# Third layer's feed-forward: second product with tokens as the stationary side, added to h straight from PSUM

## The edit

The second product takes 96 tokens of one image as the stationary side and all 256 columns of W2 as the moving side, so that its result has tokens on partitions. VectorE multiplies it by the share, a scalar for each partition, and adds it to h directly from PSUM; it takes the layer norm's statistics of each pair of images in the same loop. The product of the share and b2 is added to h beforehand. The share no longer goes through a transpose and DRAM, and the boundary behind this stage neither turns yT back nor adds nor takes statistics.

```diff
@@ boundary @@
-            for i in range(IMAGES if made is None and first is None else 0):
+            for i in range(IMAGES if made is None and first is None and not added else 0):
...
-            for i in range(IMAGES if made is None else 0):
+            for i in range(IMAGES if made is None and not added else 0):
...
-            dve.wait_ge(core.h_ready.sem, core.h_ready.value(0, IMAGES))
-            nc.vector.bn_stats(core.stats[:, IMAGES - 1, :], h[:, IMAGES - 1, :]).then_inc(core.stats_ready.sem, 1)
...
+            if not added:
+                dve.wait_ge(core.h_ready.sem, core.h_ready.value(0, IMAGES))
+                nc.vector.bn_stats(core.stats[:, IMAGES - 1, :], h[:, IMAGES - 1, :]).then_inc(core.stats_ready.sem, 1)
...
@@ gelu_expert @@
+    PAIRS = 2
+    RING = 4
...
-    share = sb("expert_share", [P, TOKENS])
+    share = sb("expert_share", [R, IMAGES])
...
-        @block.sync
-        def _(sp):
-            shares_out(sp)
-            sp.dma_start(share[:, :], scratch[EXPERTS - 1:EXPERTS, :].broadcast_to([P, TOKENS])).then_inc(S.w_in[1].sem, 16)
...
             def down(t):
                 pe.wait_ge(S.hid_ready.sem, S.hid_ready.value(0, (t + 1) * JOBS))
-                pe.wait_ge(S.part_made.sem, S.part_made.value(0, t - 1))
-                for m in range(DK):
-                    for k in range(HK):
-                        last = nc.tensor.matmul(ps[:, 4 + 2 * (t % 2) + m, 0:CT], w2[:, k, m * P:(m + 1) * P],
-                                                hid[:, t % 2, k, :], start=k == 0, stop=k == HK - 1)
-                last.then_inc(S.out_ready.sem, 1)
+                for j in range(PAIRS):
+                    n = t * PAIRS + j
+                    if n >= RING:
+                        pe.wait_ge(S.part_made.sem, S.part_made.value(0, n - RING + 1))
+                    for b in range(2):
+                        i = 2 * j + b
+                        for k in range(HK):
+                            last = nc.tensor.matmul(ps[0:R, 4 + n % RING, b * D:(b + 1) * D], hid[:, t % 2, k, i * R:(i + 1) * R],
+                                                    w2[:, k, :], start=k == 0, stop=k == HK - 1)
+                    last.then_inc(S.out_ready.sem, 1)
...
                 if t == 0:
-                    turned_shares(pe)
-                    pe.wait_ge(S.rank_ready.sem, S.rank_ready.value(0, 2))
+                    pe.wait_ge(S.rank_ready.sem, S.rank_ready.value(0, 1))
...
             prepare(dve)
-            choices(dve)
-            dve.wait_ge(S.w_in[1].sem, S.w_in[1].value(0, 16))
-            for t in range(CHUNKS):
-                dve.wait_ge(S.out_ready.sem, S.out_ready.value(0, t + 1))
-                for m in range(DK):
-                    nc.vector.scalar_tensor_tensor(S.yT[:, m, tokens(t)], ps[:, 4 + 2 * (t % 2) + m, 0:CT], bias(core, "b2", m),
-                                                   share[:, tokens(t)], ALU.add, ALU.mult)
+            probs = choices(dve)
+            dve.drain()
+            nc.vector.tensor_copy(share[:, :], probs[:, :, EXPERTS - 1])
+            dve.drain()
+            dve.sem_inc(S.rank_ready.sem, 1)
+            for i in range(IMAGES):
+                nc.vector.scalar_tensor_tensor(S.h[:, i, :], row(core, "b2", R), share[:, i:i + 1], S.h[:, i, :], ALU.mult, ALU.add)
+            dve.drain()
+            for n in range(PAIRS * CHUNKS):
+                dve.wait_ge(S.out_ready.sem, S.out_ready.value(0, n + 1))
+                for b in range(2):
+                    i = 2 * n + b
+                    nc.vector.scalar_tensor_tensor(S.h[:, i, :], ps[0:R, 4 + n % RING, b * D:(b + 1) * D], share[:, i:i + 1], S.h[:, i, :],
+                                                   ALU.mult, ALU.add)
                 dve.drain()
                 dve.sem_inc(S.part_made.sem, 1)
+                for i in (2 * n, 2 * n + 1):
+                    nc.vector.bn_stats(S.stats[:, i, :], S.h[:, i, :])
+                dve.drain()
+                for i in (2 * n, 2 * n + 1):
+                    nc.vector.bn_aggr(S.moments[:, i, :], S.stats[:, i, :])
...
@@ run_stages @@
         boundary(nc, core, final=final if n == len(stages) - 1 else None, ahead=ahead, kept=kept, rows_to=rows_to, made=made,
-                 by_place=n == 1)
+                 by_place=n == 1, added=n == 5)
```

More of the change, by code:

```diff
@@ L91 @@
     ("q0", DK), ("k0", DK), ("o0", DK), ("q1", DK), ("k1", DK), ("o1", DK), ("t1", DK),
-    ("q2", DK), ("k2", DK), ("o2", DK), ("q3", DK), ("k3", DK), ("o3", DK), ("b1", HK), ("b2", DK)])
-ROW, ROW_COLS = _columns([("v0", D), ("v1", D), ("v2", 2 * D), ("g2", 2 * D), ("v3", D), ("b3", D), ("r0", EXPERTS)])
+    ("q2", DK), ("k2", DK), ("o2", DK), ("q3", DK), ("k3", DK), ("o3", DK), ("b1", HK)])
+ROW, ROW_COLS = _columns([("v0", D), ("v1", D), ("v2", 2 * D), ("g2", 2 * D), ("v3", D), ("b2", D), ("b3", D), ("r0", EXPERTS)])
 CON, CON_COLS = _columns([
@@ L162, in __init__ @@
         self.routed = Signal(nc, ctx, "routed")
-        self.share_out = Signal(nc, ctx, "share_out")
         self.hid_ready = Signal(nc, ctx, "hid_ready")
@@ L304, in _, with boundary @@
             act.dma_start(core.far_in[:, :], dram["far"]).then_inc(core.weights_in.sem, 16)
-def boundary(nc, core, first=None, final=None, kept=None, ahead=(), rows_to=None, made=None, by_place=False):
+def boundary(nc, core, first=None, final=None, kept=None, ahead=(), rows_to=None, made=None, by_place=False, added=False):
     ident = col(core, "ident")
@@ L394, in _ @@
                 return
-            dve.wait_ge(core.h_ready.sem, core.h_ready.value(0, IMAGES))
-            nc.vector.bn_stats(core.stats[:, IMAGES - 1, :], h[:, IMAGES - 1, :]).then_inc(core.stats_ready.sem, 1)
[L397 to L400, removed]
+            if not added:
+                dve.wait_ge(core.h_ready.sem, core.h_ready.value(0, IMAGES))
+                nc.vector.bn_stats(core.stats[:, IMAGES - 1, :], h[:, IMAGES - 1, :]).then_inc(core.stats_ready.sem, 1)
+                dve.wait_ge(core.stats_ready.sem, core.stats_ready.value(0, IMAGES))
+                nc.vector.bn_aggr(core.moments[:, IMAGES - 2, :], core.stats[:, IMAGES - 2, :])
+                nc.vector.bn_aggr(core.moments[:, IMAGES - 1, :], core.stats[:, IMAGES - 1, :])
+                dve.drain()
             nc.vector.tensor_scalar(core.var[:, 0, :], core.moments[:, :, 1], EPS, None,
@@ L455, in _ @@
                 sp.wait_ge(core.stored.sem, 16 * IMAGES // 4)
-    if made is None:
+    if made is None and not added:
         core.back_ready.close(IMAGES if first is None else IMAGES // 2)
-    core.h_ready.close(IMAGES)
+    if not added:
+        core.h_ready.close(IMAGES)
     if final is None:
-        for s in (core.stats_ready, core.xn_ready, core.xt_ready, core.xt_done):
+        for s in (core.xn_ready, core.xt_ready, core.xt_done) + (() if added else (core.stats_ready,)):
             s.close(IMAGES)
@@ L2094, in place_attention, with router @@
         S.bank_free[b].close(len(range(b, len(order), 4)))
-def router(nc, core, ctx, layer, scratch, slots=None, shares=None):
+def router(nc, core, ctx, layer, slots=None, shares=None):
     S = core
@@ L2111, in router @@
     before = sb("before", [SEQ, IMAGES, EXPERTS])
-    share = sb("share_sb", [SEQ, EXPERTS, IMAGES])
     top = sb("top", [SEQ, 6, IMAGES])
-    shareT = sb("shareT", [P, SEQ])
     ident = col(core, "ident")
@@ L2121, in router @@
     flat = S.yT[:, 0, 0:CT]
-    for s in (S.flat_ready, S.flat_copied, S.bias_ready, S.product_ready, S.part_ready, S.rank_ready, S.routed, S.share_out, S.slots_ready):
+    for s in (S.flat_ready, S.flat_copied, S.bias_ready, S.product_ready, S.part_ready, S.routed, S.slots_ready):
         s.turns(0)
@@ L2143, in logits_of @@
                              start=True, stop=True).then_inc(S.product_ready.sem, 1)
[L2145 to L2148, removed]
     def prepare(dve):
@@ L2188, in choices @@
         dve.drain()
[L2189 to L2192, removed]
+        if layer == 3:
             best(lv, first[:, :, :], top[:, 0, :])
@@ L2196, in choices @@
             best(work[:, :, :], second[:, :, :], top[:, 1, :])
-        if layer == 3:
             nc.vector.tensor_tensor(second[:, :, :], second[:, :, :], first[:, :, :], ALU.add)
@@ L2236, in choices @@
                 dve.sem_inc(S.slots_ready.sem, 1)
[L2237 to L2243, removed]
+        return lv
     def exponents(act):
@@ L2248, in exponents @@
         nc.scalar.activation(logit[:, :, :], logit[:, :, :], ACT.Exp).then_inc(S.part_ready.sem, 1)
[L2250 to L2253, removed]
     def end():
@@ L2257, in end, with gelu_expert @@
         S.bias_ready.close(2 if layer == 3 else 1)
-        S.product_ready.close(2)
+        S.product_ready.close(2 if layer == 3 else 1)
         S.part_ready.close(1)
[L2260 to L2263, removed]
+        if layer == 3:
             S.slots_ready.close(2)
         S.routed.close(1)
```

(47 more changed lines are left out.)

## The program it belongs to

```python
def _L2_ffn_ref(x, Wr, W1, b1, W2, b2):
    E = 8
    B, S, H = x.shape                      # 16, 96, 256
    xf = x.reshape(-1, H)
    probs = jax.nn.softmax(xf @ Wr.T, axis=-1)
    eid = E - 1
    h = jax.nn.gelu(xf @ W1[eid] + b1[eid], approximate=False)   # 1024 wide
    y = (h @ W2[eid] + b2[eid]) * probs[:, eid:eid + 1]
    return y.reshape(B, S, H)
...
h = h + _L2_ffn_ref(_layernorm(h, axis=-1), ...)
h = h + _L3_attn_ref(_layernorm(h, axis=-1), ...)
```

## Baseline

| | |
|---|---|
| time, median of 3 runs | 1554.03 us (1552.34 to 1554.61) |
| the profiled execution's own time | 1556.68 us |
| its span in the trace | 1554.9 us |
| mean granted TensorE clock | 0.832 |
| TensorE busy | 1131.2 us, 73% of the span |
| VectorE busy | 853.9 us, 55% |
| ScalarE busy | 535.2 us, 34% |
| first matmul of this feed-forward's router | 1030.0 us |
| last matmul of its second product ends | 1120.0 us |
| first matmul of the next layer's projections | 1142.2 us |

### Its profile

The page is one execution under the profiler, slowest core; times in us unless marked ns, Lnnn a source line. Parts: engine busy times, 40 slices in busy tenths (PEclk is TensorE's granted clock), DMA queues, the critical chain, the costliest instruction groups (busy, mean ns, idle before and its releaser), DMA issues. The chain is left out here.

```text
span 1554.9 us, 20576 instructions
## 1 busy us (share of the span) xinstructions
PE 1131.2 (73%) x7471; PEld 723.4 (47%) x7471; DVE 853.9 (55%) x1727; ACT 535.2 (34%) x945; POOL 203.9 (13%) x207
## 2 busy tenths in 40 slices
PE   6888765896388569309698988779958776039995
PEld 5454434464244345105354544545534443039995
DVE  4566665362756465782644644450256875337773
ACT  0654422232256535743222322332143423013331
POOL 0200000564100000000011211100000000552222
PEclk9788976898599879759668999869968996559998
DMA  5200018222200000000000000010000001135553
GB/s 184 82 1 1 2 42 338 67 77 72 54 1 2 1 0 1 0 0 16 1 1 0 0 0 0 6 50 21 0 1 1 1 1 55 44 115 153 158 160 65
DMA packets 24762, 68.96 MB, mean 44 GB/s; under 512 B 3680, under 2 KB 16200, under 8 KB 21920
## 3 DMA queue, kind: packets, MB, share of 16 engines
q1 hardware_dynamic: 14896, 47.52, 9.0%
q0 software_dynamic: 8864, 16.18, 4.3%
q10 hardware_dynamic: 912, 4.06, 0.8%
HBM read 52.44 MB, written 18.32 MB: 46 GB/s over the span
## 5 line engine op out<-in xcount | busy, mean ns | idle before, releaser
L2837 ACT ACTIVATE gelu_out<-ps 128x768 f32<-128x768 f32 x32 | 26.0, 813 | 163.1 <-PE ps L265 154.1
L3017 PE MATMUL ps<-gate_act,downT 128*128 128x384 f32 x96 | 33.0, 508 | 65.5 <-DVE gate_act L3187 65.5
L1484 DVE RECIPROCAL recip<-ps 128x96 f32<-128x96 f32 x64 | 48.4, 756 | 55.2 <-PE ps L1417 52.4
L350 PE MATMUL ps<-con,xn 96*128 96x96 f32 x192 | 32.6, 370 | 58.6 <-DVE xn L418 58.6
L1390 PE MATMUL ps<-wide,stat 64*96 64x384 f32 x256 | 65.1, 589 | 12.6 <-ACT wide L1598 10.0
L383 DVE TENSOR_TENSOR h<-ps,h 96x256 f32<-96x256 f32 x96 | 37.3, 393 | 65.0 <-PE ps L342 65.0
L708 PEld LDWEIGHTS ps<-vals,weights 96*96 96x96 f32 x512 | 54.5, 189 | 29.3 <-DVEq L934 15.1
L3009 PE MATMUL ps<-xT,yT 128*128 128x384 f32 x192 | 63.7, 495 | 4.7 <-DVE xT L3112 4.7
L708 PE MATMUL ps<-vals,weights 96*96 96x64 f32 x512 | 58.7, 277 | 7.4 <-DVEq L934 7.2
L2701 POOL DMA_INDIRECT xT<-rows,source x31 | 33.4, 1076 | 230.4 <-DVEq L2667 219.3
L2452 PE MATMUL ps<-expert_raw,x_turned 128*128 x124 | 60.5, 612 | 0.0
(11 more groups left out here) (383 smaller groups left out, 2832.5 us busy)
## 6 DMA issues: line engine op xcount, KB each, us to landing
w_raw<-in_moe SPq DMA_DIRECT2D x16, 1024.0 KB, 5.1
expert_raw<-in_moe SPq DMA_DIRECT2D x8, 768.0 KB, 7.8
xb<-zeros POOLq DMA_DIRECT2D x8, 387.0 KB, 5.8
rows_in<-xb SPq DMA_DIRECT2D x8, 387.0 KB, 5.8
late_w<-in_att SPq DMA_DIRECT2D x1, 3072.0 KB, 26.2
rows_back<-made SPq DMA_DIRECT2D x8, 384.0 KB, 8.6
raw_w<-in_raw SPq DMA_DIRECT2D x1, 2304.0 KB, 16.8
expert_w<-in_moe SPq DMA_DIRECT2D x1, 2048.0 KB, 9.3
```

Of the source, the lines that this page charges most:

```text
L350: last = nc.tensor.transpose(forth[i % RING][:, m, :], xn[:, i % XN, m * P:(m + 1) * P], ident[0:SEQ, 0:SEQ])
L1484: nc.vector.reciprocal(recip[:, :], made[:, 1, :])
L3017: last = nc.tensor.matmul(ps[:, 2 * c + m, 0:CT], downT[:, k, m * P:(m + 1) * P], gate[:, k, c * CT:(c + 1) * CT], start=k == 0, stop=k == ...
```

## Measured

| | before | after |
|---|---|---|
| time, median of 11 runs | 1554.0 us (1551.0 to 1555.7) | 1561.9 us (1559.1 to 1568.2) |
| the profiled execution's own time | 1556.7 us | 1565.6 us |
| its span | 1554.9 us | 1563.8 us |
| router to next projections, in the trace | 112.1 us | 115.2 us |
| next attention: its first projection to the next square root | 163.9 us | 170.3 us |

The account below looks back on a forecast made before the run. TensorE was taken to bound the feed-forward, with a VectorE-bound stretch of add and statistics behind it. The terms +13.9 - 0.6 - 10.3 summed to +3.0 us, giving 1557.0 us, range 1553.5 to 1561.0.

Parts of the forecast that it names:

- The second product costs 13.9 us more: Feed-forward's second product: 256 pieces at 0.216 us instead of 128 at 0.3225, 55.2 us for 41.3, adding 13.9 us.
- The boundary gives 10.3 us back: From the last matmul to the square root: 14.1 us shrink to about 3.8 us, saving 10.3 us.
- The pause for the turned shares: In the feed-forward: 0.38 us of idle and the shares' transpose go, giving about 0.6 us back.
- the clock's term: At the next projections: clock 0.50 before, expected to fall again, so nothing; at full speed some 3 us back, about 1554.
- The strongest way to slower: Second product: narrow matmuls take 0.233 us or their weight loads show, 4.5 us more, 1561.5 us; slower overall had chance 0.43.

## Afterwards

### Why the prediction was wrong

**The main cause.** The change cost 7.9 us in the medians (1554.0 to 1561.9). In the traces 3.05 us are its own cost, and the rest, 3.4 to 6.5 us by trace, is lost in the next layer's attention, whose code is untouched: 163.9 and 163.8 us before, 170.3, 167.5 and 167.2 in three traces of the changed kernel (one of them with an added operation of 0.22 us that delayed nothing). There TensorE's clock falls to its lower level in pauses in which it stayed up before. In one of them TensorE waited 2.55 us before and 2.56 us after; behind it eight projection pieces took 2.85 us before and 4.61 us after. A stretch of 3.2 us that begins some 3 us behind this pause tells all traces apart: its clock was 0.50 in the five with an attention of 167 to 170 us, and 1.00 in the six with 161 to 164 us. What did it is that this attention starts 3 us later. The kernel before with nothing but a 3.0 us delay at that place took 1561.3 us, where 1557.3 was its local sum, and its attention 167.7 and 170.4 us. The longer dense stretch of matmuls in the changed feed-forward (99 us for 86) is not needed for the loss, as that control keeps the old stretch. It does not force it either: with seven small operations added in front of the square root, the changed kernel keeps the long stretch, and its attention took 163.8 us.

**The second product costs 13.9 us more: right.** Three quarters of the stationary columns mean 256 pieces for 128. A piece took 0.216 us, as another line of the same shape had shown, and with a quarter of the sum left out the stage was 13.82 us shorter.

**The boundary gives 10.3 us back: right.** From the last matmul to the square root 14.1 us became 3.9, 10.2 less. That the load of ScalarE's square-root table comes into the open was foreseen. It ends that stretch, together with the activation behind it: when 1.72 us of VectorE work were added in front of the square root, 1.3 of them hid under these two, and the start moved by 0.38 us. The Trainium skill, page "ScalarE: Activation LUTs", section "What ACT_TABLE_LOAD costs", gives about 1283 ns for the load; the trace agrees, with 1.28 us.

**The pause for the turned shares gives 0.6 us back: right.** From the first hidden-layer matmul to the first of the second product 23.53 us became 22.80, 0.73 less. The three terms summed to +3.0 us; the window from router to projections grew by 3.05.

**The step that failed** is the clock's term, "I expect it to fall again in the shorter lull, so nothing there". The clock did fall again, and it was 0.50 when the projections began, as said. But this looked at the clock in the boundary and at the first matmuls behind it alone, and put the rest of the attention at nothing; the traces show 3.4 to 6.5 us there. In these 164 us TensorE waits for VectorE again and again, for 2.6 us at most, and whether the clock falls in a pause changed with the start. Read in windows of 0.4 us, the clock came up 6.2 us after the first projection in the changed kernel, 5.8 us before the change. With about 0.4 us more delay in the changed kernel it came up after 5.8 us again, the attention took 163.8 us, and the kernel 1558.5 us (10 runs) against 1561.9 (11 runs). The place of this first rise is not the whole rule. It came after 2.8 us in one trace of the delayed kernel before (attention 167.7 us) and after 2.9 us in the changed kernel with a quarter of the second product left out (161.0 us).

**The strongest way to slower, 1561.5 us, hit the time by the wrong cause.** It laid the loss on the narrow matmuls and their weight loads. They ran as summed, 0.216 us a piece.

**The range** ended at 1561.0 us. It allowed 3 us for the clock as a gain and nothing for the clock as a loss.

**What stays open.** The kernel before delayed by 3.4 us took 1561.3 us in the median of 6 runs, while its one trace (1555.9 us, its fastest) shows an attention of 163.8 us and no loss. Either its other runs lost the time in the attention after all, or elsewhere; no trace tells. So it is shown that a start 3.0 us later brings the longer attention (five traces of five), but not that a shift of 3.4 us avoids it in every run. Why one such attention takes 167 us and the next 170 is open as well. Both lengths were seen in the changed kernel and in the delayed one; the traces show only that the two of 170 us have a second stretch at the lower clock, 102.8 to 108.4 us after the first projection. The stages ahead of the router also vary: the router's first matmul lay between 1023.6 and 1030.0 us in the traces. A second trace of the changed kernel was of an execution of 1556.9 us, as fast as one of the kernel before (1556.5 us), with the longer attention (167.2 us) and a router that started 5.0 us earlier. So how the 7.9 us of the medians divide between the attention and these stages is not settled by three traces.

### What to carry to other kernels

A sum of local terms, even when each holds to 0.2 us, is good for the stage it was made for; behind it, a stage in which TensorE waits often and shortly changed by 3 to 6 us in 164 here for a shift of its start, with no instruction changed. Before crediting or blaming a change of some tenths of a per cent, cut the traces at landmarks and compare stage by stage, and run the old kernel with a plain delay of the same size as a control. Delays a little shorter and longer belong to it, as 1.5 us cost only itself here (1555.5 us, 10 runs) and 3.0 us cost 7. Turning a product so that 96 of 128 stationary columns are used costs a third more TensorE time. It pays only where what it saves is bigger; here it cost 13.9 us and saved 10.9.

### What the runs showed of the hardware

- The clock's changes stood at a fixed place to the work by the time this stage began. The rise nearest to the router's first matmul came 8.7 us after it in all eleven traces, though that matmul started anywhere from 1023.6 to 1030.0 us. The Trainium skill, page "TensorE: Matmul & The Clock Gate", section "What's actually happening", says that the gate's watch runs free, is not reset when a kernel starts, and that the place of the change therefore varies. The traces agree for the start of the kernel: the clock's first fall came anywhere from 17.5 to 37.6 us after the span's start. They differ from it here, deep in the kernel, where the place to the work did not vary. That stretches of matmuls which end with a rise of the clock bring the work into step with it would explain this; it was not tested.
- In the changed kernel the runs of lower mean clock are the long ones. Its six runs of 1559.1 to 1561.9 us had a clock of 0.832 to 0.834, its five of 1565.4 to 1568.2 us had 0.827 to 0.831.
- Two traces of different kernels with the same start, the changed one and the delayed one, show attentions of 170.33 and 170.37 us, and two others 163.80 and 163.83: the stage repeats to 0.04 us where the clock's changes fall alike. They need not fall alike for the same kernel with the same start: the delayed kernel before gave 167.7 and 170.4 us.
- A stretch at the lower clock can cost nothing. From 37 to 43 us after the first projection the clock was 0.50 in the first trace of the kernel before and 1.00 in the second, and their attentions took 163.91 and 163.83 us.
